# Cross attention of a decoder layer: queries evicted ahead of an older group's norm, the norm spread between exps, GpSimd's root ahead of its splits

### What does this kernel compute?

```python
x = x + attn(_layernorm(x), ...)                   # a recurrence over time
x = x + xattn(_layernorm(x), ctx, ctx, ...)        # 16 heads of 16, 77 keys a batch
x = x + ffn(_layernorm(x), ...)                    # 16 experts, the best 2 for each token

# xattn
qh = (q @ wq.T + bq); kh = (k @ wk.T + bk); vh = (v @ wv.T + bv)      # split into heads
attn = softmax(einsum('bhqd,bhkd->bhqk', qh * SCALE, kh))
out = einsum('bhqk,bhkd->bhqd', attn, vh) @ wo.T + bo
# ffn, its gate
logits = xt @ Wg.T + bg
top_vals, top_idx = jax.lax.top_k(logits, 2)
```

### What was edited?

ScalarE evicts the transposed queries of the next group (evac_t) ahead of the three weight pieces. In groups with a next one, the norm and row copies of group g-1 (norm_3, rows_hi) no longer stand ahead of the eviction of the projected queries (evac_q) but between the exps of the second half: two tiles of the norm after each of the first two exps, the row copies after the third. The last two groups keep their order. GpSimd computes the root for the norm (root3) ahead of its first three splits.

```diff
@@ GpSimd
                 if attn:
                     add_bo(g)
+                if out:
+                    root3(g - 1)
                 if attn and nxt:
                     for k in range(PIECES):
                         split(g * (2 * PIECES) + (A_PIECES + k), k % 2)
-                if out:
-                    root3(g - 1)
                 if log:
                     scatter(g - 2, par)
@@ ScalarE
-            def norm_3(g):
-                act.wait_ge(s["rs3_r"], g + 1)
-                for j in range(GT):
+            def norm_3(g, j0=0, j1=GT):
+                if j0 == 0:
+                    act.wait_ge(s["rs3_r"], g + 1)
+                for j in range(j0, j1):
@@ ScalarE, body
                 if log:
                     pair_exp(g - 2)
+                if nxt:
+                    evac_t(g + 1)
                 if attn and nxt:
                     for k in range(PIECES):
                         whi(g * (2 * PIECES) + (A_PIECES + k), k % 2, WIN[0], g * 16 + 32)
-                if nxt:
-                    evac_t(g + 1)
                 if attn and not nxt:
                     for c in range(NCH):
                         exps(g, 1, c)
-                if out:
+                if out and not nxt:
                     norm_3(g - 1)
                     rows_hi(g - 1, 1 - par, b - 1 + par)
                 if nxt:
                     evac_q(g + 1, 1 - par)
                 if attn and nxt:
                     for c in range(NCH):
                         exps(g, 1, c)
+                        if out and c < 2:
+                            norm_3(g - 1, 2 * c, 2 * c + 2)
+                        if out and c == 2:
+                            rows_hi(g - 1, 1 - par, b - 1 + par)
                         if c >= NCH - PIECES:
                             k = c + 2 * PIECES - NCH
                             whi(g * (2 * PIECES) + (A_PIECES + k), k % 2, WIN[1], g * 16 + 32)
```

### What did one profiled run look like?

One profiled execution on the slowest core, in us unless ns is written; L12 is line 12 of the kernel. 1 busy time (PEld: TensorE's weight loads), 2 busy tenths in 40 slices (PEclk: granted clock), 3 DMA queues, 4 the chain that ended last, 5 costly groups with the idle time before them and its releaser, 6 DMA issues.

```text
span 739.9 us, 13490 instructions
## 1 busy us (share of the span) xinstructions
PE 603.0 (82%) x3148; PEld 310.9 (42%) x3149; DVE 491.0 (66%) x1381; ACT 327.7 (44%) x739; POOL 350.7 (47%) x433
## 2 busy tenths in 40 slices
PE   1896888879999899999999952199999999999910
PEld 0675424523244343535353432045555555555500
DVE  4677224771766859695878665167777777777796
ACT  3853644215566666666566331033333333333330
POOL 4865633331534677577758256223333333333353
PEclk9998986656999999999999995599999999999975
DMA  9802000057000101010101012733333333333397
GB/s 316 296 6 19 0 1 0 1 196 234 1 1 6 45 14 58 5 57 0 58 0 58 15 43 96 156 67 88 84 94 80 90 88 91 83 87 97 91 380 267
DMA packets 93219, 62.37 MB, mean 84 GB/s; under 512 B 68186, under 2 KB 78558, under 8 KB 93056
## 3 DMA queue, kind: packets, MB, share of 16 engines
q1 hardware_dynamic: 85168, 44.04, 21.9%
q0 software_dynamic: 6864, 16.86, 6.8%
q10 hardware_dynamic: 1152, 1.06, 0.6%
HBM read 27.97 MB, written 25.56 MB: 72 GB/s over the span
## 4 chain that ended last, share of the span: by engine, by line
PE 54%; DVE 15%; ACT 8%; issue 8%; DMA 6%; SPq 5%; POOL 2%; ACTq 1%; DVEq 0%; POOLq 0%
PE bank L1037 5%; PE bank L866 4%; PE bank L1163 4%; PE bank L1160 4%; PE bank L1161 4%; DMA AR<-xs_rows 3%; PE bank L891 3%; PE bank L855 3%; PE bank L1017 2%; PE bank L1019 2%; DVE X L1639 2%; PE bank L1172 2%; PE bank L1158 2%; PE bank L909 2%; SPq L379 2%
## 5 line engine op out<-in xcount | busy, mean ns | idle before, releaser
L588 POOL DMA_INDIRECT y_rows<-AR x79 | 77.1, 976 | 163.9 <-ACT AR L815 160.6
L491 POOL TENSOR_TENSOR W<-STG,W 128x512 f16<-128x512 f32 (+1 forms) x48 | 56.2, 1172 | 104.9 <-ACT W L620 103.5
L804 ACT ACTIVATE AR<-AR 128x256 f32<-128x256 f32 x79 | 32.9, 417 | 157.9 <-DVE AR L1585 156.4
L548 POOL DMA_INDIRECT xs_rows<-AR,SLOT x64 | 63.4, 991 | 27.5 <-issue 18.0
L1410 DVE RECIPROCAL AR<-bank 128x512 f32<-128x512 f32 x16 | 53.7, 3353 | 34.1 <-PE bank L1037 34.1
L1585 DVE TENSOR_SCALAR AR<-bank 128x256 f32<-128x256 f32 x79 | 33.5, 424 | 49.9 <-PE bank L1163 47.9
L720 ACT ACTIVATE AR<-bank 128x512 f32<-128x512 f32 (+1 forms) x80 | 47.5, 594 | 39.3 <-PE bank L1023 39.2
L1160 PE MATMUL bank<-W,AR 128*128 x158 | 60.4, 382 | 0.0
L1161 PE MATMUL bank<-W,AR 128*128 x158 | 60.4, 382 | 0.0
L1396 DVE TENSOR_REDUCE MX<-bank 128x4 f32<-128x308 f32 x128 | 55.3, 473 | 3.5
L1601 DVE TENSOR_TENSOR AR<-bank,AR 128x256 f16<-128x256 f32 x79 | 33.5, 424 | 23.8 <-ACT AR L808 23.7
(11 more groups left out here) (229 smaller groups left out, 1420.6 us busy)
## 6 DMA issues: line engine op xcount, KB each, us to landing
W<-in_wexp SPq DMA_DIRECT2D x16, 768.0 KB, 5.6
W<-y_rows SPq DMA_DIRECT2D x8, 1024.0 KB, 14.5
X<-in_x SPq DMA_DIRECT2D x4, 1024.0 KB, 12.2
out<-X SPq DMA_DIRECT2D x8, 512.0 KB, 8.1
CST<-in_cst SPq DMA_DIRECT2D x1, 1309.0 KB, 8.9
AR<-xs_rows SPq DMA_TRANSPOSE x79, 2.7
AR<-xs_rows SPq DMA_DIRECT2D x79, 1.0 KB, 1.7
y_rows<-AR POOLq DMA_INDIRECT x79, 2.4
```

The source lines that it names most:

```text
L491: pool.tensor_tensor(w[:, 1], STG[:, q], w[:, 0], ALU.subtract).then_inc(s["w_split"], 1)
L548: pool.indirect_dma_start(xs_rows, bass.IndirectOffsetOnAxis(ap=SLOT[:, par, k, j:j + 1], axis=0), RB[:, par, j, :], None, bounds_check=XS ...
L588: pool.indirect_dma_start(y_rows, bass.IndirectOffsetOnAxis(ap=NIX[:, k:k + 1], axis=0), CY[:, k, :], None, bounds_check=TOPK * NTOK - 1, ...
```

### How fast was the old version?

| | |
|---|---|
| median of three runs | 740.66 us (738.16 to 741.19) |
| profiled execution, its time | 741.73 us |
| profiled execution, its span | 739.9 us |
| busy: TensorE | 603.0 us (82%) |
| busy: VectorE | 491.0 us (66%) |
| busy: GpSimd | 350.7 us (47%) |
| busy: ScalarE | 327.7 us (44%) |
| one group of the cross attention, 301.40 to 336.30 us | 34.90 us |
| in it busy: TensorE, VectorE, GpSimd, ScalarE | 32.21, 28.01, 21.99, 21.78 us |

### Did it help?

The edit cost 1.3% of the run time.

| | before | after |
|---|---|---|
| median | 740.84 us (737.5 to 742.49, 10 runs) | 750.77 us (746.32 to 751.45, 10 runs) |
| profiled execution, its time | 741.73 us | 749.79 us |
| profiled execution, its span | 739.9 us | 748.0 us |

The ratio is 1.013, 95% interval 1.0108 to 1.0153: the change makes the kernel slower by about 9.9 us. It was to be 746.0 us, and 750.77 us lies just outside the range of 739.0 to 750.0.

The account below looks back on a forecast made before the run. The prediction took ScalarE's chain to the last exp of the cross attention's second half as the bound. Six groups, each 1.35 us later less 0.45 us regained by VectorE, add 5.4 us: 746.0 us, range 739.0 to 750.0.

Parts of the forecast that it names:

- the first mechanism: Second half of the cross attention: row copies after the third exp start the last exp 1.35 us late in six groups.
- the early eviction of the queries would gain nothing: Ahead of the second half: queries ready 0.7 to 1.3 us earlier, but little gained, as VectorE's maxima don't move.
- the row copies would hold up the exps: ScalarE, after the third exp: 1.33 us of copies find no gap; last exp starts at 332.05 instead of 330.70.
- VectorE would get back time for a small operation: Operation at L1468, 1.11 us during a GpSimd split, 0.135 us at shortest: up to 0.96 us back, 0.45 us counted.
- 6 x (1.35 - 0.45): Six groups with a norm and a next group: last exp 1.35 us late less VectorE's 0.45 us, 5.4 us in all.
- The way to the other side: Second half: VectorE keeps all 0.96 us, maxima start that early, ScalarE's chain ends 0.3 us sooner; about 739 us.

### Why was the prediction wrong?

The forecast was 746.0 us, slower by 5.4 us; the kernel took 750.77 us against 740.84 us, slower by 9.9 us. The direction and the first mechanism were right; two things were left out. Times below that are said to lie between group 0 and group 7 run from one group's matmuls of probabilities and values (second half) to the other's, 10.17 us more in the changed kernel's trace.

- That the early eviction of the queries would gain nothing, because VectorE comes to them only after its reciprocal and product, was right. With the norm moved out from ahead of it, the row copies behind the last exp, and nothing else changed, the kernel took 740.63 us, as before.
- That the row copies would hold up the exps, which follow each other at a steady pace there, was right, and it is the main cause. From the third to the fifth exp it is 4.92 us instead of 3.70 us, 1.22 us more where 1.35 us was forecast. With only the norm and the copies moved the kernel took 754.78 us; with the copies then behind the last exp, 740.63 us.
- That VectorE would get back time for a small operation (128x4) stalled by GpSimd's split was right, also in size: 0.45 us a group was counted, and 0.51 us came on average. In the group read, 0.96 us came (0.14 us instead of 1.11 us). In another only 0.12 us came, since a cast met the later split and took 1.09 us instead of 0.17 us, as the forecast allowed for. With the root put back behind the splits the stall moved to a copy (0.96 us instead of 0.17 us) and a cast, and the kernel took 757.06 us. By the Trainium skill, "SBUF — State Buffer", section "SBUF: two separate sides", VectorE in some of its instructions and GpSimd contend for a shared pair of ports, which the one that starts first holds for its whole instruction while the other is blocked. The trace agrees: the stalled operation ends at 316.06 us, within 0.03 us of the split's end at 316.03 us.
- The step that failed is the sum, "6 x (1.35 - 0.45)": it priced a group by the later last exp alone. What the sum stands for measured 4.0 us over the six groups, 0.67 us each (1.18 us of delay less 0.51 us), where 0.9 us each was forecast. TensorE's wait ahead of the products of probabilities and values grew from 0.61 us to 1.83 us, since TensorE and VectorE were done sooner and ScalarE later. In three groups the granted clock then fell to its lower level (0.66 on average over the 5 us that follow in one of them), which cost 1.7 us each, 5.1 us in all. With TensorE kept busy by extra matmuls in that wait, no clock fell in the groups; 2.7 us came back between group 0 and group 7, as waits for GpSimd took the rest, and the time (748.81 us) can't be told from the changed kernel's.
- That clock was 1.00 throughout the groups of the profile before, and the forecast took it as given. By the Trainium skill, "TensorE: Matmul & The Clock Gate", part 1, a monitor of recent activity halves the clock of TensorE when it isn't busy enough. The traces agree that the clock has two levels, 1.2 and 2.4 GHz (rows of 0.50 and 1.00), and that in these six groups it fell only behind the longer idles. The length of the idle doesn't settle it: in the changed kernel 1.8 us was followed by a fall in three groups and by none in a fourth.
- The prediction took GpSimd as no limit and left its chain out. As the transposes are evicted first, the weight pieces, the splits and the scatter (eight row writes to the experts' input, issued by GpSimd) begin later: the scatter 10.84 us after VectorE's first add of the group, before 8.31 us. Behind them GpSimd computes the low fp16 part of the rows (the low rows), which must be ready before the next query norm, and there was little to spare: with GpSimd made some 2 us longer per group and nothing else changed, the kernel took 747.17 us. In the changed kernel this wait shows once (1.4 us, 1.1 us of the loss), as the late exps and the slower clock hide it elsewhere.
- The way to the other side, 739 us, had ScalarE's chain end 0.3 us sooner if VectorE kept all of the 0.96 us. By the forecast's own terms it ends 1.35 - 0.96 = 0.39 us later then, and in the group where VectorE kept it all the products started 0.26 us later.

So the loss has two causes that cover for each other. With the row copies of the changed kernel put behind the last exp it took 753.17 us, no less: the wait for GpSimd's low rows, up to 2.0 us, came in their place, and the clock fell there. Neither cause costs time in the kernel that spreads the norm, puts the copies behind the last exp and leaves the rest as it was, at 740.63 us. The early eviction of the transposes gained nothing where it could be seen alone: with norm and copies spread and the root behind the splits, the kernel took 757.06 us with it (ratio 1.0221) and 754.78 us without (1.019), and it moved the scatter from 8.32 us to 12.63 us after the first add. What it is worth with the row copies out of the way and GpSimd in time was not tried. Open is also a part of the 3.1 us behind the last group: one slow output projection is 1.7 us of it, and the other 1.4 us is a longer wait for a DMA ahead of the experts' first matmul.

### What carries over to other kernels?

Work moved into an engine's idle time is free only as far as that idle time goes: in a loop where exps, other work of the same engine and score matmuls already keep one pace, find the gap with the waits of the timeline and move no more than fits in it. Ask of each wait that grows on TensorE whether its clock was at the upper level before: the slower matmuls behind the wait can cost more than the wait. And before calling an engine idle, follow its order to the point where another waits for it; a share of 60% can go with one microsecond to spare.

### What did the runs show of the hardware?

- A single idle of 1.6 to 1.8 us, in a loop in which TensorE is busy for about 90%, was followed by a fall of the granted clock in part of the cases: in the changed kernel after three of four idles of 1.8 us, and with only the norm and the copies moved after two of four. The fall lasted for as little as one stretch of matmuls (5.57 us instead of 3.88 us), and with the changed kernel's copies behind the last exp twice for about 10 us (an output projection of 6.04 us instead of 3.71 us). Where the idle ahead of the matmuls of probabilities and values was 0.5 to 0.7 us, they never ran at the lower clock.
- Operations of VectorE that take 0.14 to 0.17 us took 0.69 to 1.12 us when they met a split of GpSimd (128x512, 1.16 us); these were copies, a cast and an operation with one source. The reciprocal of 128x512 out of PSUM kept its 3.36 us (from 318.42) while two splits ran beside it (318.31 to 320.59).
- At the start of the groups the clock rises at one of two times some 10 us apart, in kernels with the change and without: the first products come at about 174 us or 178 us, and their second half at about 190 us or 195 us.
